# Attention scores of depth 64 in the two halves of the array, even heads beside odd heads

## The chip, the cores and the metric

The kernel runs on one core of a Trainium2 chip. The metric is the device time of one execution in microseconds. The engines are named as in the profile: PE is TensorE's matmul, PEld its weight load, DVE is VectorE, ACT is ScalarE, POOL is GpSimd, SP is SyncE, which here only issues DMA.

## The reference

One transformer block: multi-head self-attention over x of shape 16 x 512 x 128 with 16 heads of depth 8, a residual and a layer norm, then a mixture of 8 experts (the best two for each token, a capacity, a fallback) with a residual and a layer norm. What the change touches is this:

```python
qkv = jnp.einsum('bse,ef->bsf', x, w_qkv)
...
scores = jnp.einsum('bhsd,bhtd->bhst', q, k) * scale
attn = jax.nn.softmax(scores, axis=-1)
out = jnp.einsum('bhst,bhtd->bhsd', attn, v)
```

All of it is float32.

## The kernel before

**Scores from three parts.** q and k are split into three bf16 parts each (`PARTS`). All nine products of a part of q with a part of k stand under one another as rows of one operand: 9 x 8 = 72 rows (`QK_ROWS`). So a single bf16 matmul of depth 72 gives a score tile in float32 accuracy. The parts go through DRAM (`qk_rows`) and come back as `q_stack` and `k_stack`, 72 partitions, 16 heads, 512 positions, two buffers each.

**Two passes over the scores.** The softmax needs the maximum of each query before the exponential. Pass one (`score_max`, L340, matmul on L349) puts queries on the output's partitions, 128 queries by 512 keys, and DVE's `maximum` (L565) takes the negative maximum along the keys into `neg_max`. PE transposes the maxima (`t_max`), ACT and DVE split them into three bf16 parts (`max_part`), and SP writes these by DMA as rows 72 to 74 of `q_stack` (`rows`, L198), where `k_stack` holds ones. Pass two (`score_exp`, L353, matmul on L364) is of depth 75, has keys on the output's partitions, and gives the score less the maximum; ACT's `exps` (L444) writes the exponential to `probs`. `pv` (L375) multiplies it with v and a column of ones in four column strips of 32, one for each of the four heads of a group; the ones give the denominator.

**Units.** A batch is 16 units (`UNITS`): four groups of four heads, and in each group four tiles of 128 keys. In unit u PE issues four matmuls of pass two (heads 0 to 3 of the group) and four of pass one (the four query tiles of one head, 12 heads ahead, so that most are of the next batch), in the order written out by hand in `ORDER`: exp 0, max 0, exp 1, exp 2, max 1, exp 3, max 2, max 3. Then comes a task from the table `AT`, if the unit has one: `t_xT`, `t_qk` and `t_v` for later batches, `t_norm`, `t_outT` and `t_proj` to finish the output, `t_max` for the maxima. All tasks share the one bank `misc_ps`. Last is `pv` of unit u - 1.

**Banks.** PSUM has eight banks: three for the maxima (`max_ps`), three for the exponentials (`exp_ps`), one for `pv`, one for the tasks. Tile n goes to bank n % 3 and waits until the reader of tile n - 3 is done (`before_bank`, the semaphores `max_done` and `exp_done`). Each engine works its instructions off in the order in which they are written. The semaphores `scores_a` and `scores_b` tell DVE and ACT of a ready tile.

**Around the loop.** Batches 0, 1, 14 and 15 are written out, the others are a loop of two batches. Ahead of the loop the first 12 heads' maxima are made (48 tiles). SP's stream per batch is: the load of z, three row DMAs for the upper half of the heads, six stores of parts, two stack loads for the lower half, three row DMAs for the next batch's lower half, two stack loads for the upper half. DVE fills partitions 64 to 127 of `k_stack` with ones once per buffer (L614). After attention the feed-forward part follows in a block of its own.

Of the kernel before, what the change touches and what calls it, by code (L numbers as in the profile page):

```python
# [12 lines left out]
P = 128  # L13
# [7 lines left out]
ROWS = QK_ROWS + PARTS  # L21
HALF = H // 2
GROUP = 4
# [7 lines left out]
ORDER = (((0,), (0,)), ((1,), (1, 2)), ((2, 3), (3,)))  # L31
# [4 lines left out]
def attention(nc, ctx, block, x_dram, wqkv_dram, wout_dram, ident, ident_dram, z, moments, std, rstd, w_r, early_loads):  # L36
# [24 lines left out]
    neg_max = [sb(f"neg_max{i}", [P, HALF, ST], F32) for i in range(2)]  # L61
# [22 lines left out]
    k_ones_set = sem("k_ones_set")  # L84
# [42 lines left out]
    def head_for_maxima(b, c, u, known):  # L127

        if u < H - LEAD:
            return b, c, u + LEAD  # L130
        if known is None or known < BATCH - 1:
            return b + 1, 1 - c, u - (H - LEAD)
        return None

# [37 lines left out]
    def _(sp):  # L172
# [12 lines left out]
        def stack_load(b, c, half):  # L185

            sp.wait_ge(parts_out, 32 * PARTS * (b + 1))
            hs = slice(half * HALF, (half + 1) * HALF)
            for qk, stack in enumerate((q_stack[c], k_stack[c])):
                sp.dma_start(stack[0:QK_ROWS, hs, :].rearrange("p h s -> p (h s)"),  # L190
                             rows_dram[c, qk].rearrange("n m d h s -> (n m d) (h s)")[:, hs.start * S:hs.stop * S]
                             ).then_inc(stack_in[c][half], 16)

        def rows(b, c, half):

            sp.wait_ge(mpart3, 2 * b + half + 1)
            for n in range(PARTS):
                sp.dma_start(q_stack[c][QK_ROWS + n:QK_ROWS + n + 1, half * HALF:(half + 1) * HALF, :],  # L198
                               max_part[half][:, n, :]).then_inc(mrow_in[half], 16)

        for b in (0, 1):
            parts_to_dram(b, b)
            sp.wait_ge(k_ones_set, b + 1)
# [79 lines left out]
    def _(pe):  # L283
# [26 lines left out]
        def t_max(b, half, count):  # L310
# [3 lines left out]
            nc.tensor.transpose(misc_ps[0:HALF * ST, 0:P], neg_max[half][:, :, :].rearrange("p h t -> p (h t)"),  # L314
# [25 lines left out]
        def score_max(b, c, h, tiles=range(ST)):  # L340

            if h % HALF == 0 and 0 in tiles:
                pe.wait_ge(stack_in[c][h // HALF], 16 * (b - c) + 32)
            for t in tiles:

                n = ST * h + t
                if not isinstance(b, int) or b > 0 or n >= BANKS:
                    pe.wait_ge(max_done, TILES_B * b + before_bank(n))
                nc.tensor.matmul(max_ps[:, n % BANKS, :], q_stack[c][0:QK_ROWS, h, t * P:(t + 1) * P],  # L349
                                 k_stack[c][0:QK_ROWS, h, :], start=True, stop=True).then_inc(scores_a, 1)  # L350

        def score_exp(b, c, u, heads):

            g, t = u // ST, u % ST
            if u % (UNITS // 2) == 0 and 0 in heads:

                pe.wait_ge(mrow_in[u // (UNITS // 2)], 48 * b + 48)
            for j in heads:
                h = g * GROUP + j

                n = GROUP * u + j
                if not isinstance(b, int) or b > 0 or n >= BANKS:
                    pe.wait_ge(exp_done, TILES_B * b + before_bank(n))
                nc.tensor.matmul(exp_ps[:, n % BANKS, :], k_stack[c][0:ROWS, h, t * P:(t + 1) * P],  # L364
                                 q_stack[c][0:ROWS, h, :], start=True, stop=True).then_inc(scores_b, 1)
# [21 lines left out]
        for h in range(LEAD):  # L387
            score_max(0, 0, h)
            if h == HALF:
# [1078 lines left out]
```

## Time and profile before

| what | value |
|---|---|
| median of 3 runs | 1180.23 us (1176.9 to 1180.76) |
| profiled execution | 1184.51 us, its span 1182.8 us |
| PE busy | 1071.7 us (91% of the span) |
| DVE busy | 878.4 us (74%) |
| ACT busy | 756.3 us (64%) |
| POOL busy | 262.4 us (22%) |
| score loop | from 62.12 us to about 905 us |
| one batch | 52.1 us (the same stack load goes out at 427.25 and 479.36) |

The busy time of PE contains the latency of each matmul, and matmuls overlap: 1024 of them of about 0.38 us start 0.22 us apart where nothing holds them. So the share tells that PE always has something in flight, and the step between starts tells how full the array is. The granted clock of TensorE is 1.00 in most of the loop, which is 2.4 GHz; 0.5 is 1.2 GHz.

### The profile page before, as it was taken

Reading aid. Unit: us, or ns where it says so; the run is one execution under the profiler, and the core shown is the slowest. Engines: PE = TensorE matmul, PEld = TensorE weight load, DVE = VectorE, ACT = ScalarE, POOL = GpSimd, SP = SyncE. Lnnn points to the kernel's source line nnn. Section 1 sums busy time; section 2 is a strip of 40 time slices with the busy share of each in tenths; the row PEclk is TensorE's granted clock in tenths of the full one; section 3 lists DMA queues with packets and bytes.
Section 4 is the critical chain, followed back from the end, with each engine's and each line's share of the span. In section 5 each row is a group of like instructions: output and inputs, shape, how many; then the busy total and the mean of one; then the engine's idle time right before and its main releaser. Section 6 shows DMA issues by size and latency. Waiting matters only on the chain. (4 is left out here: it accounts for less than half of the span.)

```text
span 1182.8 us, 21523 instructions
## 1 busy us (share of the span) xinstructions
PE 1071.7 (91%) x6008; PEld 459.5 (39%) x6008; DVE 878.4 (74%) x1853; ACT 756.3 (64%) x1471; POOL 262.4 (22%) x225
## 2 busy tenths in 40 slices
PE   4899999999999999999999999999996997679970
PEld 1123333333333333343333334333322565567650
DVE  4878788887888787888888788888842569983116
ACT  2057778776877778687877878777775653124324
POOL 3101102020202012020202102020000013768655
PEclk9999999998999999999999999999998899889995
DMA  4704251433324151523424251432000830023246
GB/s 134 224 20 136 74 149 56 128 104 78 120 60 137 43 163 57 139 84 96 122 59 135 78 145 51 129 101 71 11 2 0 249 116 1 1 65 90 26 86 216
DMA packets 91672, 110.96 MB, mean 94 GB/s; under 512 B 10321, under 2 KB 80209, under 8 KB 86993
## 3 DMA queue, kind: packets, MB, share of 16 engines
q1 hardware_dynamic: 86608, 103.36, 30.7%
q0 software_dynamic: 4992, 6.82, 3.0%
q8 instruction: 25, 0.41, 0.1%
q14 instruction: 47, 0.38, 0.1%
HBM read 57.53 MB, written 51.84 MB: 92 GB/s over the span
## 5 line engine op out<-in xcount | busy, mean ns | idle before, releaser
L565 DVE TENSOR_REDUCE neg_max<-max_ps 128x1 f32<-128x512 f32 x1024 | 656.5, 682 | 157.8 <-PE max_ps L349 157.6
L444 ACT ACTIVATE probs<-exp_ps 128x512 f32<-128x512 f32 x1024 | 542.7, 604 | 204.4 <-PE exp_ps L364 193.4
L349 PE MATMUL max_ps<-k_stack,q_stack 72*128 72x512 bf16 x1024 | 362.7, 394 | 5.9 <-DMA k_stack<-qk_rows 5.1
L364 PE MATMUL exp_ps<-q_stack,k_stack 75*128 75x512 bf16 x1024 | 352.2, 386 | 10.2 <-ACT probs L444 10.2
L375 PE MATMUL pv_ps<-probs,v_ones 128*32 128x512 f32 x2048 | 275.5, 610 | 4.6 <-ACT out_raw L497 2.9
L364 PEld LDWEIGHTS exp_ps<-q_stack,k_stack 75*128 75x128 bf16 x1024 | 99.2, 98 | 372.7 <-ACT probs L444 287.3
L243 POOL TENSOR_TENSOR rest<-whole,part 128x512 f32<-128x512 f32 x32 | 36.9, 1153 | 580.0 <-ACT whole L459 580.0
L349 PEld LDWEIGHTS max_ps<-k_stack,q_stack 72*128 72x128 bf16 x1024 | 99.7, 97 | 96.1 <-DVE neg_max L565 30.9
L1135 ACT ACTIVATE hidden<-h_ps,fb_sb 128x512 f32<-128x512 f32 x64 | 43.7, 688 | 45.5 <-PE h_ps L981 45.5
L375 PEld LDWEIGHTS pv_ps<-probs,v_ones 128*32 128x32 f32 x2048 | 40.6, 108 | 79.1 <-ACT probs L444 32.6
L981 PE MATMUL h_ps<-x1T,fw_sb 128*128 128x512 f32 x128 | 66.6, 650 | 0.7 <-ACT x1T L1116 0.7
L995 PE MATMUL y_ps<-fw_sb,hidden 128*128 128x128 f32 x512 | 63.3, 281 | 1.5 <-ACT y_fb L1140 1.5
L995 PEld LDWEIGHTS y_ps<-fw_sb,hidden 128*128 128x128 f32 x512 | 61.6, 197 | 7.1 <-issue 6.2
L248 POOL TENSOR_TENSOR part<-rest,part 128x512 bf16<-128x512 f32 x32 | 36.9, 1156 | 83.1 <-ACT part L466 83.1
L258 POOL TENSOR_TENSOR z_stage<-z,attn_out 128x512 f32<-128x512 f32 x16 | 20.3, 1267 | 117.3 <-ACT attn_out L489 117.3
L1140 ACT COPY y_fb<-y_ps 128x512 f32<-128x512 f32 x16 | 9.4, 585 | 57.7 <-PE y_ps L995 57.7
L300 PE MATMUL misc_ps<-xT,w_qkv 128*128 128x512 f32 x64 | 36.9, 660 | 7.7 <-ACTq L461 6.3
L916 POOL DMA_INDIRECT sum_rows<-gathered,to_row x24 | 36.8, 1534 | 19.4 <-DMA sum_rows<-gathered,to_row 10.9
L928 POOL TENSOR_TENSOR gatheredT<-gatheredT,parts 128x1152 bf16<-128x1152 bf16 x8 | 33.4, 4179 | 28.2 <-DVE gatheredT L1331 28.2
L322 PE MATMUL misc_ps<-ident,out_raw 128*128 128x128 f32 x256 | 38.5, 272 | 0.7 <-ACT out_raw L497 0.7
L497 ACT COPY out_raw<-pv_ps 128x512 f32<-128x512 f32 x64 | 37.9, 592 | 1.2 <-PE pv_ps L375 1.2
L897 POOL TENSOR_TENSOR y_fb<-y_fb,fb_sb 128x512 f32<-128x512 f32 (+1 forms) x16 | 25.4, 1661 | 56.3 <-ACT y_fb L1140 56.3
(163 smaller groups left out, 844.8 us busy)
## 6 DMA issues: line engine op xcount, KB each, us to landing
qk_rows<-part SPq DMA_DIRECT2D x96, 384.0 KB, 3.9
q_stack<-qk_rows SPq DMA_DIRECT2D x32, 576.0 KB
k_stack<-qk_rows SPq DMA_DIRECT2D x32, 576.0 KB
x_stage<-in_L_attn_x POOLq DMA_DIRECT2D x16, 256.0 KB, 4.3
z<-in_L_attn_x SPq DMA_DIRECT2D x16, 256.0 KB, 8.3
x_rows<-z SPq DMA_DIRECT2D x16, 256.0 KB, 2.4
sum_rows<-z SPq DMA_DIRECT2D x16, 256.0 KB, 2.8
z<-sum_rows SPq DMA_DIRECT2D x16, 256.0 KB, 5.9
```

The lines of the kernel that those rows point to most:

```text
L243: nc.gpsimd.tensor_tensor(rest[qk][:, :], whole[qk][:, :], part[qk][:, 0, :], ALU.subtract).then_inc(rest_done, 1)
L248: nc.gpsimd.tensor_tensor(part[qk][:, 2, :], rest[qk][:, :], part[qk][:, 1, :], ALU.subtract).then_inc(parts_done, 1)
L322: last = nc.tensor.transpose(misc_ps[:, t * P:(t + 1) * P], out_raw[g % 2][:, t * P:(t + 1) * P], ident[:, :])
L349: nc.tensor.matmul(max_ps[:, n % BANKS, :], q_stack[c][0:QK_ROWS, h, t * P:(t + 1) * P], k_stack[c][0:QK_ROWS, h, :], start=True, stop=Tru ...
L364: nc.tensor.matmul(exp_ps[:, n % BANKS, :], k_stack[c][0:ROWS, h, t * P:(t + 1) * P], q_stack[c][0:ROWS, h, :], start=True, stop=True).the ...
L375: mm = nc.tensor.matmul(pv_ps[VW * j:VW * (j + 1), :], v_ones[v_slot][:, t, g * GROUP + j, :], probs[u % 2][:, j, :], start=(t == 0), stop ...
L444: nc.scalar.activation(probs[u % 2][:, j, :], exp_ps[:, n % BANKS, :], ACT.Exp, scale=SCALE).then_inc(exp_done, 1)
L497: nc.scalar.copy(out_raw[g % 2][:, :], pv_ps[:, :]).then_inc(raw_done, 1)
L565: nc.vector.tensor_reduce(neg_max[h // HALF][:, h % HALF, t:t + 1], max_ps[:, (ST * h + t) % BANKS, :], AX.X, ALU.max, negate=True).then_i ...
L981: nc.tensor.matmul(h_ps[:, f, :], fw1[:, f * P:(f + 1) * P], x1T[:, k, :], start=True, stop=True).then_inc(h_wr, 1)
L995: mm = nc.tensor.matmul(y_ps[:, t * P:(t + 1) * P], hidden[place(k) % 2][:, f, t * P:(t + 1) * P], fw2[:, f, :], start=(f == 0), stop=(f = ...
L1135: nc.scalar.activation(hidden[at % 2][:, f, 0:width], h_ps[:, f, 0:width], ACT.Gelu, bias=bias[:, f:f + 1]).then_inc(h_rd, 1)
```

## The change

Each pair of heads, one even and one odd, shares the 128 partitions: the even head's rows stand in partitions 0 to 63, the odd head's in 64 to 127. Of the 72 rows of a head the first 64 go to `q_main` and `k_main`, the other 8 to `q_tail` and `k_tail`, where the three rows of the maximum follow them. The rest of the tail is zero in `q_tail` and one in `k_tail`. A tile for the exponential is now two matmuls of depth 64 into one bank, main and tail, added up in PSUM. A tile for the maximum is the main matmul alone (the eight rows left out are the products of the last part with the last; the maximum only shifts the exponent). In a unit there are two chunks, each of two heads: main, main, tail, tail, then two maxima, one of an even and one of an odd head. Stack loads become eight DMAs where there were two, row DMAs six where there were three. The heads are sorted by parity in the weights on the host.

```diff
+RG = P // 2
+TAIL = QK_ROWS - RG
+PAIRS = H // 2
 HALF = H // 2
+HP = PAIRS // 2
...
-ORDER = (((0,), (0,)), ((1,), (1, 2)), ((2, 3), (3,)))
+FIRST = 0
...
-    q_stack = [sb(f"q_stack{i}", [P, H, S], BF16) for i in range(2)]
-    k_stack = [sb(f"k_stack{i}", [P, H, S], BF16) for i in range(2)]
+    q_main = [sb(f"q_main{i}", [P, PAIRS, S], BF16) for i in range(2)]
+    k_main = [sb(f"k_main{i}", [P, PAIRS, S], BF16) for i in range(2)]
+    q_tail = [sb(f"q_tail{i}", [P, PAIRS, S], BF16) for i in range(2)]
+    k_tail = [sb(f"k_tail{i}", [P, PAIRS, S], BF16) for i in range(2)]
...
-            return b, c, u + LEAD
+            return b, c, (u + LEAD) // 2
...
+    def rows_of(parity):
+        return slice(RG * parity, RG * parity + RG)
+
+    def parity_of(slot):
+        return FIRST if slot == 0 else 1 - FIRST
...
-            for qk, stack in enumerate((q_stack[c], k_stack[c])):
-                sp.dma_start(stack[0:QK_ROWS, hs, :].rearrange("p h s -> p (h s)"),
...
+            for qk, (main, tail) in enumerate(((q_main[c], q_tail[c]), (k_main[c], k_tail[c]))):
+                src = rows_dram[c, qk].rearrange("n m d h s -> (n m d) h s")
+                for parity in range(2):
+                    hs = slice(half * HALF + parity * HP, half * HALF + (parity + 1) * HP)
+                    ps_ = slice(half * HP, (half + 1) * HP)
+                    sp.dma_start(main[rows_of(parity), ps_, :], src[0:RG, hs, :]).then_inc(stack_in[c][half], 16)
+                    sp.dma_start(tail[RG * parity:RG * parity + TAIL, ps_, :], src[RG:QK_ROWS, hs, :]
+                                 ).then_inc(stack_in[c][half], 16)
...
+            for parity in range(2):
+                for n in range(PARTS):
+                    row = RG * parity + TAIL + n
+                    sp.dma_start(q_tail[c][row:row + 1, half * HP:(half + 1) * HP, :],
+                                 max_part[half][HP * ST * parity:HP * ST * (parity + 1), n, :]).then_inc(mrow_in[half], 16)
...
+        def score_max(b, c, pair, t, slot):
+
+            n = 2 * (ST * pair + t) + slot
+            if not isinstance(b, int) or b > 0 or n >= BANKS:
+                pe.wait_ge(max_done, TILES_B * b + before_bank(n))
+            rows = rows_of(parity_of(slot))
+            nc.tensor.matmul(max_ps[:, n % BANKS, :], q_main[c][rows, pair, t * P:(t + 1) * P],
+                             k_main[c][rows, pair, :], start=True, stop=True).then_inc(scores_a, 1)
+
+        def score_exp(b, c, u, j):
 
             g, t = u // ST, u % ST
...
+            n = GROUP * u + j
+            if not isinstance(b, int) or b > 0 or n >= BANKS:
+                pe.wait_ge(exp_done, TILES_B * b + before_bank(n))
+            nc.tensor.matmul(exp_ps[:, n % BANKS, :], k_main[c][rows_of(j % 2), 2 * g + j // 2, t * P:(t + 1) * P],
+                             q_main[c][rows_of(j % 2), 2 * g + j // 2, :], start=True, stop=False)
+
+        def score_tail(b, c, u, j):
+
+            g, t = u // ST, u % ST
+            n = GROUP * u + j
+            if u % (UNITS // 2) == 0 and j == 0:
+
+                pe.wait_ge(mrow_in[u // (UNITS // 2)], 96 * b + 96)
+            nc.tensor.matmul(exp_ps[:, n % BANKS, :], k_tail[c][rows_of(j % 2), 2 * g + j // 2, t * P:(t + 1) * P],
+                             q_tail[c][rows_of(j % 2), 2 * g + j // 2, :], start=False, stop=True).then_inc(scores_b, 1)
...
+        for pair in range(LEAD // 2):
+            if pair % HP == 0:
+                stacks_ready(0, 0, pair // HP)
+            for t in range(ST):
+                for slot in range(2):
+                    score_max(0, 0, pair, t, slot)
+            if pair == HP:
                 t_max(0, 0, PRO - 1)
...
-                for tiles, heads in ORDER:
-                    score_exp(b, c, u, heads)
-                    if ahead is not None:
-                        score_max(*ahead, tiles)
+                ahead = maxima_for(b, c, u, known)
+                if ahead is not None and ahead[2] % HP == 0 and u % 2 == 0:
+                    stacks_ready(ahead[0], ahead[1], ahead[2] // HP)
+                for i in range(GROUP // 2):
+                    t = u % 2 * 2 + i
+                    score_exp(b, c, u, 2 * i)
+                    score_exp(b, c, u, 2 * i + 1)
+                    score_tail(b, c, u, 2 * i)
+                    score_tail(b, c, u, 2 * i + 1)
+                    for slot in range(2):
+                        if ahead is not None:
+                            score_max(*ahead, t, slot)
...
-            nc.vector.memset(k_stack[b][64:P, :, :], 1.0).then_inc(k_ones_set, 1)
+            nc.vector.memset(q_tail[b][:, :, :], 0.0).then_inc(tails_set, 1)
+            nc.vector.memset(k_tail[b][:, :, :], 1.0).then_inc(tails_set, 1)
...
+    by_parity = np.arange(H).reshape(2, HP, 2).swapaxes(1, 2).reshape(H)
+    arrays["L0_attn_w_qkv"] = np.concatenate([w_qkv[:, 0:2][:, :, by_parity].swapaxes(2, 3).reshape(E, 2 * E),
```

DVE's maxima, the wait of the first one in a half and the counts of the semaphores follow the new order of tiles.

## Rows read from the trace of the kernel before

**Rows 1.** Windows: two stretches of the attention part, all engines

```profile
870.00:905.00 35.00, 29.55 (x180) 8.41 (x182) 4.88 (x21) 27.79 (x55) 2.54 (x2) 1.00 0.01 1
400.00:452.00 52.00, 51.87 (x303) 19.57 (x302) 43.68 (x87) 40.39 (x80) 7.78 (x7) 1.00 0.37 102
```

**Rows 2.** Grouped instructions: busy us, mean ns, idle before, over the span

```profile
L565 DVE TENSOR_REDUCE neg_max<-max_ps 128x1 f32<-128x512 f32 x1024 | 656.5, 682 | 157.8 <-PE max_ps L349 157.6
L444 ACT ACTIVATE probs<-exp_ps 128x512 f32<-128x512 f32 x1024 | 542.7, 604 | 204.4 <-PE exp_ps L364 193.4 <-issue 5.3 <-ACT whole L459 4.9
L349 PE MATMUL max_ps<-k_stack,q_stack 72*128 72x512 bf16 x1024 | 362.7, 394 | 5.9 <-DMA k_stack<-qk_rows 5.1 <-DVE neg_max L565 0.7
...
L375 PE MATMUL pv_ps<-probs,v_ones 128*32 128x512 f32 x2048 | 275.5, 610 | 4.6 <-ACT out_raw L497 2.9
```

**Rows 3.** Timeline, a unit without task: start us, us, engine, line, operation

```profile
413.78 0.39 PE L364 MATMUL exp_ps<-q_stack,k_stack 75*128 75x512 bf16 x1
...
414.01 0.38 PE L349 MATMUL max_ps<-k_stack,q_stack 72*128 72x512 bf16 x1
...
414.21 0.60 ACT L444 ACTIVATE probs<-exp_ps 128x512 f32<-128x512 f32 x1 [0.65 <-PE exp_ps L364]
414.23 0.59 PE L364 MATMUL exp_ps<-q_stack,k_stack 75*128 75x512 bf16 x2
414.43 2.54 DVE L565 TENSOR_REDUCE neg_max<-max_ps 128x1 f32<-128x512 f32 x4 [1.16 <-PE max_ps L349]
...
414.86 0.10 PEld L364 LDWEIGHTS exp_ps<-q_stack,k_stack 75*128 75x128 bf16 x1 [0.31 <-ACT probs L444]
414.88 0.38 PE L364 MATMUL exp_ps<-q_stack,k_stack 75*128 75x512 bf16 x1
...
414.96 0.30 PEld L349 LDWEIGHTS max_ps<-k_stack,q_stack 72*128 72x128 bf16 x2
415.10 0.59 PE L349 MATMUL max_ps<-k_stack,q_stack 72*128 72x512 bf16 x2
...
415.62 1.06 PE L375 MATMUL pv_ps<-probs,v_ones 128*32 128x512 f32 x8
...
416.62 0.39 PE L364 MATMUL exp_ps<-q_stack,k_stack 75*128 75x512 bf16 x1
```

**Rows 4.** Timeline, the following unit, with a transposition as its task

```profile
417.94 0.59 PE L349 MATMUL max_ps<-k_stack,q_stack 72*128 72x512 bf16 x2
...
418.37 0.60 PE L322 MATMUL misc_ps<-ident,out_raw 128*128 128x128 f32 x4
...
418.90 1.07 PE L375 MATMUL pv_ps<-probs,v_ones 128*32 128x512 f32 x8
```

**Rows 5.** Timeline, one of the last 12 units, which have no maxima

```profile
882.80 0.82 PE L364 MATMUL exp_ps<-q_stack,k_stack 75*128 75x512 bf16 x3
...
883.94 0.39 PE L364 MATMUL exp_ps<-q_stack,k_stack 75*128 75x512 bf16 x1 [0.32 <-ACT probs L444]
...
884.26 1.07 PE L375 MATMUL pv_ps<-probs,v_ones 128*32 128x512 f32 x8
```

**Rows 6.** Timeline, end of the prologue

```profile
56.31 1.93 SPq L198 DMA_DIRECT2D q_stack<-max_part  x3
...
62.12 0.63 PE L364 MATMUL exp_ps<-q_stack,k_stack 75*128 75x512 bf16 x1
```

**Rows 7.** SP's issues in one batch, and landing of the maxima rows

```profile
432.18 1.78 SPq L198 DMA_DIRECT2D q_stack<-max_part  x3
437.78 0.30 SPq L190 DMA_DIRECT2D q_stack<-qk_rows  x1
...
q_stack<-max_part SPq DMA_DIRECT2D x3, 8.0 KB, 3.0
```

**Rows 8.** Timeline of PE after its longest stall inside the loop

```profile
386.48 0.39 PE L364 MATMUL exp_ps<-q_stack,k_stack 75*128 75x512 bf16 x1 [1.77 <-ACT probs L444]
...
387.23 1.84 PE L375 MATMUL pv_ps<-probs,v_ones 128*32 128x512 f32 x8
```

More of the change, by code:

```diff
@@ L313, in t_max @@
             misc_turn(count)
-            nc.tensor.transpose(misc_ps[0:HALF * ST, 0:P], neg_max[half][:, :, :].rearrange("p h t -> p (h t)"),
+            nc.tensor.transpose(misc_ps[0:HALF * ST, 0:P], neg_max[half][:, :, :, :].rearrange("p a q t -> p (a q t)"),
                                 ident[:, :]).then_inc(misc_wr, 1)
@@ L338, in t_proj @@
             last.then_inc(misc_wr, 1)
[L340 to L350, printed above, removed]
@@ L352, in score_exp, with stacks_ready @@
-        def score_exp(b, c, u, heads):
-            g, t = u // ST, u % ST
[L355 to L365, printed above, removed]
+        def stacks_ready(b, c, half):
+            pe.wait_ge(stack_in[c][half], 64 * (b - c) + 128)
@@ L476, in e_max @@
             if not isinstance(b, int) or b >= 1:
-                act.wait_ge(mrow_in[half], 48 * b)
+                act.wait_ge(mrow_in[half], 96 * b)
             nc.scalar.copy(max_part[half][:, 0, :], misc_ps[0:HALF * ST, 0:P]).then_inc(mpart1, 1)
@@ L559, in _, with maximum @@
     def _(dve):
-        def maximum(b, h, t):
-            dve.wait_ge(scores_a, 64 * b + 4 * h + t + 1)
-            if h % HALF == 0 and t == 0 and (not isinstance(b, int) or b >= 1):
-                dve.wait_ge(mpart1, 2 * b - 1 + h // HALF)
-            nc.vector.tensor_reduce(neg_max[h // HALF][:, h % HALF, t:t + 1], max_ps[:, (ST * h + t) % BANKS, :], AX.X, ALU.max,
-                                    negate=True).then_inc(max_done, 1)
+        def maximum(b, pair, t, slot):
+            n = 2 * (ST * pair + t) + slot
+            dve.wait_ge(scores_a, TILES_B * b + n + 1)
+            if pair % HP == 0 and t == 0 and slot == 0 and (not isinstance(b, int) or b >= 1):
+                dve.wait_ge(mpart1, 2 * b - 1 + pair // HP)
+            nc.vector.tensor_reduce(neg_max[pair // HP][:, parity_of(slot), pair % HP, t:t + 1], max_ps[:, n % BANKS, :],
+                                    AX.X, ALU.max, negate=True).then_inc(max_done, 1)
         def max_rest1(b, half):
@@ L613, in _ @@
         for b in (0, 1):
-            nc.vector.memset(k_stack[b][64:P, :, :], 1.0).then_inc(k_ones_set, 1)
+            nc.vector.memset(q_tail[b][:, :, :], 0.0).then_inc(tails_set, 1)
+            nc.vector.memset(k_tail[b][:, :, :], 1.0).then_inc(tails_set, 1)
         nc.vector.memset(eps_col[:, :, 0:1], 0.0)
         nc.vector.memset(eps_col[:, :, 1:2], EPS)
-        for h in range(LEAD):
-            for t in range(ST):
-                maximum(0, h, t)
-            if h == HALF:
+        for pair in range(LEAD // 2):
+            for n in range(2 * ST):
+                maximum(0, pair, n // 2, n % 2)
+            if pair == HP:
                 max_rest1(0, 0)
@@ L634, in body @@
                     dve.wait_ge(stats_done, b)
-                ahead = head_for_maxima(b, c, u, known)
+                ahead = maxima_for(b, c, u, known)
                 for t in range(ST):
                     if ahead is not None:
-                        maximum(ahead[0], ahead[2], t)
+                        maximum(ahead[0], ahead[2], u % 2 * 2 + t // 2, t % 2)
                     if before.startswith("norm") and t == 0:
```

22 lines of the change are left out of this document (5 added, 17 removed).

## The prediction

> **What bounds the kernel now.** I read the windows first. In a batch of the attention part PE is busy 51.87 of 52 us, DVE 43.68, ACT 40.39 [rows 1], so TensorE is the engine to look at, and DVE has about 16% to spare. The grouped instructions say what a unit costs: 1024 maxima at 682 ns on DVE, 1024 exponentials at 604 ns on ACT, 1024 score matmuls for the maxima and as many for the exponentials, and 2048 products with v, whose 610 ns lie on top of one another (275.5 us busy for 2048, 134 ns each) [rows 2]. A unit is four score tiles to exponentiate, four to maximise, a misc task or none, and the product with v of the unit before. There are 256 units, 244 of them with maxima (976 of 1024; the first 48 stand ahead of the loop).
>
> The timeline of one unit without a misc task shows the chain [rows 3]. Call the matmuls for the exponentials E0 to E3, those for the maxima M0 to M3, and count from E0 at 413.78. M0 starts at 0.23, E1 at 0.45, E2 at 0.66 (of the pair that takes 0.59, the second begins 0.38 before its end), M1 one step later, E3 at 1.10, M2 at 1.32, M3 at 1.53, pv at 1.84, the next E0 at 2.84. The step is 0.22. So PE looks full; but E3 is also exactly on time for something else. With three banks it needs the bank of E0, which ACT gives back: the exponential starts 0.43 after E0, takes 0.60, and E3's weight load follows 0.05 after its end, its matmul 0.07 after. The order written by hand puts five slots between E0 and E3, 1.08 us, just what E0, exponential and release need. In the last 12 units, without maxima, that wait shows bare: E3 at 1.14 although PE is through with the others at 0.66, and PE sits idle [rows 5]. A unit therefore has a fixed chain: E0, exponential, E3, what stands behind E3, pv.
>
> **The change part by part.**
>
> *Fewer array slots, if the halves run at once.* The score of an exponential becomes a main and a tail matmul of depth 64, that of a maximum one matmul of depth 64. Four of each were 8 slots; now it is 12 matmuls, 6 slots of 0.22 if even and odd heads run together in the two halves, 12 if not. No row of before shows two row halves at once. The nearest is the product with v, four column strips: eight matmuls of about 0.6 us pass in 1.06 [rows 3]. Bounds: 0.22 for a pair, or 0.44. I take 0.22, since these rows show strips of the array working at once.
>
> *The chain gets one slot longer ahead of the exponential.* ACT may start only after the tail T0, which is behind E0 and E1 and in E0's half, so one slot after E0: exponential at 0.22 + 0.43 = 0.65, ended at 1.25, E3 at 1.32 instead of 1.10. PE gets there early: E0E1, T0T1, M0M1 and E2 are 0.88, so it stands still for 0.44. The slots that the pairing saves are before E3, where they become idle time. Behind E3's wait, in order, are T2, T3, M2, M3, the misc task, pv and the next unit. E3, T3 and M3 are all in the odd half, so they follow one another: T3 at 1.54, M3 at 1.76, pv at M3 + 0.31 = 2.07. Before it was also two matmuls between E3 and pv. Unit: 3.06 instead of 2.84, +0.22. Units with a misc task shift alike, since task and pv stand behind M3. 244 x 0.22 = 53.7 us.
>
> M3 also needs the first maximum: M0M1 at 0.44, DVE starts 0.42 later (as 414.43 after 414.01), ends at 0.86 + 0.68 = 1.54, release 0.08: 1.62, ahead of 1.76, so DVE is not the end of it. Late next are the maxima of M2 and M3, 0.22 later in a unit 0.22 longer.
>
> *The last 12 units.* There E3 is followed by pv at 0.32 [rows 5]. Now the exponential starts one slot later and T3 stands between E3 and pv: +0.44. 12 x 0.44 = 5.3 us.
>
> *A third way of using the array.* From M3 to pv it takes 0.31, from the last of four transposes to pv 0.20, where the step of each is 0.22 and 0.11 (418.37 to 418.97 for four of 272 ns, so the last starts at 418.70) [rows 3, 4]. Both times 0.09 more than the step: what going over to four strips costs. Between M3 (418.15, the second of its pair) and the first transpose it takes 0.22, no more than the step, both using the whole array [rows 4]. With halves there is a change there too, in every unit with a misc task, behind M3, where nothing hides it. Tasks in units: 16 x 12 less 11 that the first and last batches lack, 181. Bounds: 0 (as between kinds that share a mode) and 0.09. I take 0.09, as at both changes the rows show: 16.3 us. The Trainium skill, "TensorEngine Tiling (Array Packing)", Key Properties, says that changing the tiling mode drains the engine, halves included; the rows agree for the strips, with 0.09, and none shows halves. By that rule the 16 us are due; without it the sum would be 1246.
>
> *Weights.* 12 loads instead of 8. They cost nothing now since they run under matmuls that fill the same rows: two at 414.96, 0.30 in all, while the matmuls from 414.88 on stream [rows 3]. If halves lost that cover, T0, T3 and M3 would each wait 0.10. Bounds 0 and 0.30 per unit; I take 0, as the rows show, and put the other among the rivals.
>
> *DMA and SP.* Per batch the stack loads become 16 instead of 4, the maxima rows 12 instead of 6, same bytes. Three row DMAs take 1.78 us to issue [rows 7]; six take 3.6, so the last goes out 1.8 later. They start at 432.18, and the batch's last score ended before 437.78, when the half of the load that waits for it went out; a landing takes 3.0 [rows 7]. 435.8 + 3.0 = 438.8 is just in time for the next T0, which comes after the pv behind that last score, in a batch that also lasts longer. Cost 0, at most 1 us per batch. The 12 more load issues lie where SP waits. In the prologue the transposition of the first maxima stands behind 40 tiles instead of 36, 4 x 0.60 = 2.4, and the rows take 1.9 longer: their issue started at 56.31, took 1.93, and E0 came at 62.12 [rows 6]. From 58.24 + 2.4 + 1.9 and a landing of 3.0, T0 comes at 65.5 instead of one slot after E0, at some 62.5: +3.0 us. The four fills of the tails write as many elements per lane as the two fills before: 0.
>
> **Sum.** 53.7 + 5.3 + 16.3 + 3.0 = 78.3 us on the profiled 1184.5 (span 1182.8 and 1.7 around it): 1263. The profiled run is 4.3 above the median of the runs, 1180.2, so the runs should show **1258**.
>
> **The rivals.** *No overlap of the halves.* T0 at 0.44, exponential 0.87 to 1.47, E3 1.54, then T2, T3, M2, M3 one by one, M3 at 2.40, pv at 2.71: unit 3.71, +0.87. 256 x 0.87 + 16 + 3 = 242: 1422. For it: no row shows row halves at once. Against: the strips of pv.
>
> *Weights not loaded under a matmul of the same half.* 0.30 in 244 units, 0.20 in 12: 76 on top, 1334. The Trainium skill, "TensorE: Matmul & The Clock Gate", Part 3, says that weight loads overlap with matmuls in flight only where the row group differs; the trace speaks against it, the loads at 414.96 run under matmuls over all rows.
>
> *The clock falls to 1.2 GHz* because PE idles in each unit. After a stall of 1.77 pv took 1.84 instead of 1.06 [rows 8]. All of the 3.06 but ACT's 0.67 is then stretched by 1.84 / 1.06 = 1.74, and so are the tasks, 0.41 on average (52 / 16 = 3.25 less 2.84): +1.8, +0.3 and the +0.22, 256 x 2.3 = 590: 1770. Against: in the last 12 units E3 waits in each, PE is busy 29.55 of 35.00 us, and the granted clock stays 1.00 [rows 1, 5].
>
> *Faster.* If E3 did not wait, six slots, 0.09 and pv's 1.00 would make a unit of 2.40, and DVE at 84% of 3.25 allows 2.73 on average: 244 x 0.44 less 16, about 1090. It decides from the point where bank E0 is back by the third pair, at 0.66; the rows give 1.32. That holds only if ACT ran with another bank to spare, which three banks don't give.
>
> *No change:* the longer chain and the switches would have to lie in waits that PE has today; the rows show none at E3 in a full unit.
>
> **How the numbers follow.** Forecast 0.64, weights 0.13, no overlap 0.12, clock 0.04, faster 0.05, no change 0.02. Likeliest own range 1228 (no switch cost, E0 to exponential 0.05 shorter, no prologue loss) to 1285 (rows late by 1 us per batch, first loads 3 us slower). For 8 in 10 it reaches on over the weights and a partly overlapping pair: 1228 to 1345. A difference of 0.3%, 3.5 us, is about what can be told from none. Slower 0.93, same 0.02, faster 0.05.
>
> **What would show it.** In the profile after: even and odd matmuls starting within 0.1 of each other; exponential 0 at 0.65 after E0; PE idle about 0.44 before E3, released by ACT; M3 to pv 0.31, score to transpose 0.31 instead of 0.22; a plain unit of 3.06; clock 1.00; T0 at units 0 and 8 not waiting for DMA. PE's idle time before the score matmuls should become some 100 us. Wrong if pairs start 0.22 apart (no overlap), if steps in one half are 0.32 (weights), or if E3 starts before 1.2.

## The result, and the profile after

The changed kernel takes 1270.3 us (median of 4 runs, 1268.6 to 1271.5) against 1180.5 for the kernel before beside it: 1.077 times as long, with a 95% interval of 1.074 to 1.079. The prediction said 1258, slower. The profiled execution takes 1270.5 us, its span 1268.8, so +86.0 us of span were to be accounted for and 78.3 had been worked out.

In the profile after, L375 is the main matmul of an exponential's score, L385 its tail, L366 the score for a maximum, L396 the product with v, L476 the exponential on ACT and L598 the maximum on DVE. The page's busy times, and the queue that brings instructions:

```profile
PE 1083.9 (85%) x7032; PEld 424.8 (33%) x7032; DVE 868.5 (68%) x1855; ACT 774.7 (61%) x1471; POOL 262.3 (21%) x225
...
q8 instruction: 73, 1.20, 0.4%
```

The grouped instructions that answer to [rows 2]:

```profile
L598 DVE TENSOR_REDUCE neg_max<-max_ps 128x1 f32<-128x512 f32 x1024 | 649.5, 681 | 251.2 <-PE max_ps L366 251.0
L476 ACT ACTIVATE probs<-exp_ps 128x512 f32<-128x512 f32 x1024 | 557.9, 600 | 269.1 <-PE exp_ps L385 268.6
L375 PE MATMUL exp_ps<-q_main,k_main 64*128 64x512 bf16 x1024 | 300.2, 390 | 84.4 <-ACT probs L476 70.8 <-issue 13.6
...
L385 PE MATMUL exp_ps<-q_tail,k_tail 64*128 64x512 bf16 x1024 | 255.9, 385 | 1.2 <-DMA q_tail<-max_part 1.2
```

One exponential and one maximum last as long as before (600 and 681 ns). What is new is idle time: PE waits 70.8 us for the exponential ahead of main matmuls, and DVE waits 93 us longer for PE and ACT 75 us longer than in [rows 2]. The windows that answer to [rows 1] say the same by stretch:

```profile
440.00:498.00 58.00, 53.74 (x375) 18.21 (x373) 44.28 (x90) 42.38 (x82) 8.59 (x8) 1.00 0.35 93
954.00:990.00 36.00, 29.23 (x203) 7.72 (x201) 3.65 (x18) 25.73 (x49) 2.54 (x2) 1.00 0.01 1
```

In the first stretch PE was busy in 51.87 of 52 us and is now in 53.74 of 58, at a granted clock of 1.00; the second lies in the last 12 units. The timeline of a unit without a misc task, which answers to [rows 3]:

```profile
446.45 0.39 PE L375 MATMUL exp_ps<-q_main,k_main 64*128 64x512 bf16 x2
446.46 0.10 PEld L385 LDWEIGHTS exp_ps<-q_tail,k_tail 64*128 64x128 bf16 x2
446.68 0.38 PE L385 MATMUL exp_ps<-q_tail,k_tail 64*128 64x512 bf16 x2
...
446.89 0.38 PE L366 MATMUL max_ps<-k_main,q_main 64*128 64x512 bf16 x2
...
447.09 0.60 ACT L476 ACTIVATE probs<-exp_ps 128x512 f32<-128x512 f32 x1 [0.86 <-PE exp_ps L385]
447.11 0.38 PE L375 MATMUL exp_ps<-q_main,k_main 64*128 64x512 bf16 x1
...
447.74 0.39 PE L375 MATMUL exp_ps<-q_main,k_main 64*128 64x512 bf16 x1 [0.26 <-ACT probs L476]
447.75 0.60 PE L385 MATMUL exp_ps<-q_tail,k_tail 64*128 64x512 bf16 x2
...
447.97 0.59 PE L366 MATMUL max_ps<-k_main,q_main 64*128 64x512 bf16 x2
...
448.49 1.07 PE L396 MATMUL pv_ps<-probs,v_ones 128*32 128x512 f32 x8
...
449.49 0.40 PE L375 MATMUL exp_ps<-q_main,k_main 64*128 64x512 bf16 x2
```

Two matmuls in one row lasting together 0.39, as long as one (0.38 to 0.39), are a pair that runs at once in the two halves. Counted from E0 at 446.45: T0T1 at 0.23, M0M1 at 0.44, exponential at 0.64 (0.60 long), E2 at 0.66, and then nothing until E3 at 1.29, which ACT releases. Behind E3 come T2 and, 0.22 later, T3, then M2 and M3, and pv at 2.04. The unit lasts 3.04.

The same unit with a transposition (L338) and one with a q product (L316), both on PE alone; the first answers to [rows 4]:

```profile
451.01 0.59 PE L366 MATMUL max_ps<-k_main,q_main 64*128 64x512 bf16 x2
451.53 0.66 PE L338 MATMUL misc_ps<-ident,out_raw 128*128 128x128 f32 x4
452.11 1.07 PE L396 MATMUL pv_ps<-probs,v_ones 128*32 128x512 f32 x8
```

```profile
435.66 0.59 PE L366 MATMUL max_ps<-k_main,q_main 64*128 64x512 bf16 x2
436.18 1.13 PE L316 MATMUL misc_ps<-xT,w_qkv 128*128 128x512 f32 x2
437.24 1.06 PE L396 MATMUL pv_ps<-probs,v_ones 128*32 128x512 f32 x8
```

The q product in the kernel before, on PE:

```profile
403.97 0.59 PE L349 MATMUL max_ps<-k_stack,q_stack 72*128 72x512 bf16 x2
404.40 1.02 PE L300 MATMUL misc_ps<-xT,w_qkv 128*128 128x512 f32 x2
405.35 1.06 PE L375 MATMUL pv_ps<-probs,v_ones 128*32 128x512 f32 x8
```

From the last score (0.38 before the end of its pair) to the task it is 0.31 in both, where it was 0.22. But the task itself has also become longer, which the prediction did not have: from the first transposition to pv 0.58 instead of 0.53 [rows 4], from the q product to pv 1.06 instead of 0.95.

One of the last 12 units (answers to [rows 5]) and the end of a turn of the loop over batches, both on PE:

```profile
968.75 0.39 PE L375 MATMUL exp_ps<-q_main,k_main 64*128 64x512 bf16 x1 [0.53 <-ACT probs L476]
968.75 0.60 PE L385 MATMUL exp_ps<-q_tail,k_tail 64*128 64x512 bf16 x2
969.28 1.06 PE L396 MATMUL pv_ps<-probs,v_ones 128*32 128x512 f32 x8
970.28 0.39 PE L375 MATMUL exp_ps<-q_main,k_main 64*128 64x512 bf16 x2
```

```profile
410.76 1.06 PE L396 MATMUL pv_ps<-probs,v_ones 128*32 128x512 f32 x8
414.61 0.73 PE L375 MATMUL exp_ps<-q_main,k_main 64*128 64x512 bf16 x2 [2.78 <-issue]
```

The second fence was not expected: at the end of five turns of the loop, after the last pv of the second batch, PE stands 2.4 to 3.0 us and waits for nothing that the profile shows ("issue"). Here the next pair takes 0.73, at a granted clock of 0.50. The instruction queue brought 73 packets and 1.20 MB in this execution, where it brought 25 and 0.41 in the kernel before. Between 300 and 780 us, inside the loop, it brought 37 packets, and none in the kernel before.

**Account of the span.** Between the first and the last unit of the score loop lie 87.5 us more than before, everywhere else 1.5 less. Plain units: 3.04 against 2.84 in 244 units, 48.8. The last 12: 2.88 against 2.46, 5.0. Units with a task, beyond that shift: 92 units with transpositions at 0.14, 31 with the transposition of the maxima at 0.10, 58 with products at 0.19, together 27. Ends of turns: unit 15 lasts 5.5 to 6.1 in five of the turns (+13.9), while the two units after it exceed their usual time by less than before (-4.9), net 9.0. The first two units of the first batch exceed theirs by 1.4 less. These parts come to 88.4, 0.9 more than the whole.

### The profile page after: what moved, and what is told of

Its sections match the earlier page's. It is cut to its first block and busy times, and to the rows that moved or that the text cites. A ratio compares the mean times of both kernels' runs of the same rounds, so it can differ in the third digit from the quotient of the medians.

```text
span 1268.8 us, 23854 instructions
## 1 busy us (share of the span) xinstructions
PE 1083.9 (85%) x7032; PEld 424.8 (33%) x7032; DVE 868.5 (68%) x1855; ACT 774.7 (61%) x1471; POOL 262.3 (21%) x225
## 5 line engine op out<-in xcount | busy, mean ns | idle before, releaser
L598 DVE TENSOR_REDUCE neg_max<-max_ps 128x1 f32<-128x512 f32 x1024 | 649.5, 681 | 251.2 <-PE max_ps L366 251.0
L476 ACT ACTIVATE probs<-exp_ps 128x512 f32<-128x512 f32 x1024 | 557.9, 600 | 269.1 <-PE exp_ps L385 268.6
L375 PE MATMUL exp_ps<-q_main,k_main 64*128 64x512 bf16 x1024 | 300.2, 390 | 84.4 <-ACT probs L476 70.8
L396 PE MATMUL pv_ps<-probs,v_ones 128*32 128x512 f32 x2048 | 275.4, 610 | 4.1 <-ACT out_raw L529 2.3
L366 PE MATMUL max_ps<-k_main,q_main 64*128 64x512 bf16 x1024 | 269.4, 392 | 6.8 <-DMA k_tail<-qk_rows 5.6
L385 PE MATMUL exp_ps<-q_tail,k_tail 64*128 64x512 bf16 x1024 | 255.9, 385 | 1.2 <-DMA q_tail<-max_part 1.2
L375 PEld LDWEIGHTS exp_ps<-q_main,k_main 64*128 64x128 bf16 x1024 | 73.6, 93 | 456.2 <-ACT probs L476 383.1
L366 PEld LDWEIGHTS max_ps<-k_main,q_main 64*128 64x128 bf16 x1024 | 75.7, 94 | 93.7 <-DVE neg_max L598 33.1
L396 PEld LDWEIGHTS pv_ps<-probs,v_ones 128*32 128x32 f32 x2048 | 40.7, 108 | 79.2 <-ACT probs L476 35.5
L385 PEld LDWEIGHTS exp_ps<-q_tail,k_tail 64*128 64x128 bf16 x1024 | 53.2, 95 | 2.2 <-DMA q_tail<-max_part 2.1
L316 PE MATMUL misc_ps<-xT,w_qkv 128*128 128x512 f32 x64 | 39.8, 706 | 7.7 <-ACTq L493 6.3
L338 PE MATMUL misc_ps<-ident,out_raw 128*128 128x128 f32 x256 | 42.0, 286 | 0.7 <-ACT out_raw L529 0.7
```

The lines of the kernel that those rows point to most:

```text
L316: nc.tensor.matmul(misc_ps[:, :], w_qkv[:, qk * E:(qk + 1) * E], xT[c][:, :], start=True, stop=True).then_inc(misc_wr, 1)
L338: last = nc.tensor.transpose(misc_ps[:, t * P:(t + 1) * P], out_raw[g % 2][:, t * P:(t + 1) * P], ident[:, :])
L366: nc.tensor.matmul(max_ps[:, n % BANKS, :], q_main[c][rows, pair, t * P:(t + 1) * P], k_main[c][rows, pair, :], start=True, stop=True).the ...
L375: nc.tensor.matmul(exp_ps[:, n % BANKS, :], k_main[c][rows_of(j % 2), 2 * g + j // 2, t * P:(t + 1) * P], q_main[c][rows_of(j % 2), 2 * g ...
L385: nc.tensor.matmul(exp_ps[:, n % BANKS, :], k_tail[c][rows_of(j % 2), 2 * g + j // 2, t * P:(t + 1) * P], q_tail[c][rows_of(j % 2), 2 * g ...
L396: mm = nc.tensor.matmul(pv_ps[VW * j:VW * (j + 1), :], v_ones[v_slot][:, t, g * GROUP + j, :], probs[u % 2][:, j, :], start=(t == 0), stop ...
```

## The experiments

Each was run beside the kernel before on the same chip; ratios are to that kernel.

**e1_spread: the same twelve matmuls in another order.** Theory: the loss is the longer chain E0, T0, exponential, E3, and can be undone by spreading E, M and T so that little stands behind E3. Rival: depth 64 itself is dear.

```diff
-FIRST = 0
+FIRST = 1
...
-                for i in range(GROUP // 2):
...
+                for j in range(GROUP):
+                    score_exp(b, c, u, j)
+                    if ahead is not None:
+                        score_max(*ahead, u % 2 * 2 + j // 2, j % 2)
+                    score_tail(b, c, u, j)
```

> The changed kernel with the same twelve score matmuls in a unit, in another order: exp 0, max 0, tail 0, exp 1, max 1, tail 1 and so on, the first maximum of a chunk from the odd head, so that each stands beside a matmul in the other half. Behind E3 there is only T3 then. Theory (the chain E0, T0, exponential, E3, what stands behind E3, pv sets a unit): E3 still at 1.29, T3 at 1.51, pv at 1.82, a plain unit 2.82 instead of 3.04; 244 x 0.22 = 54 us less than the changed kernel's 1270: 1217. Rival (the number of slots in the array sets the time, six pairs in both orders): no difference, 1270. Rival (the halves only overlap where the two matmuls are of one kind): slower than 1270.

Measured: 1221.7 us, ratio 1.034 (1.031 to 1.038); of the 90 us, 49 are gone. On PE, a plain unit:

```profile
422.61 0.39 PE L375 MATMUL exp_ps<-q_main,k_main 64*128 64x512 bf16 x1
...
423.90 0.39 PE L375 MATMUL exp_ps<-q_main,k_main 64*128 64x512 bf16 x1
424.01 0.38 PE L366 MATMUL max_ps<-k_main,q_main 64*128 64x512 bf16 x1
424.13 0.38 PE L385 MATMUL exp_ps<-q_tail,k_tail 64*128 64x512 bf16 x1
424.43 1.07 PE L396 MATMUL pv_ps<-probs,v_ones 128*32 128x512 f32 x8
425.43 0.39 PE L375 MATMUL exp_ps<-q_main,k_main 64*128 64x512 bf16 x1
```

E3 still starts 1.29 after E0, but pv follows it after 0.53 instead of 0.75, and the unit is 2.82. The wait ahead of E3 and what stands behind it make the time, not the depth. A plain unit is now as short as in the kernel before (2.84); what is left of the loss lies in the units with a task, the last 12 units and the ends of turns.

**e2_spread_pv_mid and e3_pv_mid: pv into the idle time.** Theory: the time ahead of E3 is free, so a pv put there costs nothing behind E3. Rival: the time is not there, or the switches eat it. e2 has e1's order, e3 that of the change. Both also copy pv's result one unit earlier on ACT.

```diff
+                    if j == 1:
+                        if u > 0:
+                            pv(b, c, u - 1)
...
-                if u > 0:
-                    pv(b, c, u - 1)
```

(In e3 the condition is `i == 0`, after the first chunk.)

> As the spread order, and pv of the unit before stands behind the second tail instead of at the unit's end; ACT's copy of pv's bank stands one unit earlier in its stream. Theory (PE is idle before E3 because of the bank): pv's 1.0 us fills that wait, a unit without task takes about 2.4 to 2.8, one with a task about 3.1 to 3.5, on average 3.1 instead of 3.55 in the changed kernel and 3.25 in the one before: about 1160. Rival (slots and changes of mode set the time): two changes of mode more in each unit with a task, 181 x 0.2 = 36 us more than the spread order, 1250 or over.

> The changed kernel in its own order of matmuls, with pv of the unit before between the two chunks, and ACT's copy of pv's bank one unit earlier. Theory (0.4 us of idle PE before E3 is what the change costs): E2 and E3 come at 1.75 with their bank long free; what binds then is the next unit's E1, which needs exponential 2; about 3.2 for a unit on average instead of 3.55: 1180, between 1165 and 1200. Rival (slots and changes of mode): 1288 or over.

Measured: e2 1184.6 (ten runs, 1180 to 1195), ratio 1.003 (1.001 to 1.006); e3 1200.0, ratio 1.015 (1.012 to 1.019). Both give back most of the loss, so the idle time can be filled; but e2 missed its 1160 by 24 us and e3 came out at the top of its range. PE at the start of a batch of e2:

```profile
437.67 0.39 PE L375 MATMUL exp_ps<-q_main,k_main 64*128 64x512 bf16 x1 [0.96 <-ACT probs L473]
...
439.82 0.60 PE L385 MATMUL exp_ps<-q_tail,k_tail 64*128 64x512 bf16 x1 [1.66 <-DMA q_tail<-max_part]
```

Two waits at a batch's edge. The first E0 waits 0.96 for an exponential: 64 tiles on three banks leave one over, so the last tile of a batch and the first of the next use the same bank. Ten of the sixteen batches have this wait. Then T0 waits 1.66 for the maxima rows. Only five batches have that, for 0.42 to 2.08, and the page has the sum, 6.3:

```profile
L385 PE MATMUL exp_ps<-q_tail,k_tail 64*128 64x512 bf16 x1024 | 326.0, 384 | 6.3 <-DMA q_tail<-max_part 6.3
```

Five batches begin behind the stall at a turn's end instead, 14.1 us in all. With pv out of the way, these are what is late next. The trace of e2 is of its slowest execution, 1194.7.

**e7_rows_first: the rows ahead of the stack load.** Theory: that DMA wait, taken for one in every batch, is what e2 lost. In SP's order the rows went out behind a load that waits for scores. The kernel is e2 with this edit (the cut shows it against the changed kernel):

```diff
-                sp.wait_ge(scores_b, TILES_B * b + TILES_B // 2)
-                stack_load(b + 2, c, 0)
             if known is None or known < BATCH - 1:
                 rows(b + 1, 1 - c, 0)
             if known is None or known < BATCH - 2:
+                sp.wait_ge(scores_b, TILES_B * b + TILES_B // 2)
+                stack_load(b + 2, c, 0)
```

> The spread order with pv in the middle, and on SP's queue the six row DMAs of the next batch's maxima ahead of the eight stack loads instead of behind them. Theory: the 24 us that the run with pv in the middle took over its expectation are T0 at each batch's start, which waited about 2 us for the last row (issued at 436.02 behind the loads, landed at 439.77, T0 at 439.82); the rows can go out at 430.8 and land at about 437: 16 x 1.3 to 2 us less, and fewer stretches at 1.2 GHz behind the wait: 1158, between 1150 and 1166, faster than the kernel before by 1 to 2.5%. Rival (the loss lies in ACT's order and the loop's end): 1180 or over.

Measured: 1189.2, ratio 1.007 (1.005 to 1.010), so no gain: the theory fell. Behind the first batch the DMA wait is gone: the median unit 0 of a batch went from 3.94 to 2.65, its mean from 3.74 to 3.28. But there were only 6.3 us of it in e2, in five batches, where the expectation had 16 x 1.3 to 2. And the five stalls at the ends of turns grew from 2.7 to 2.9 us each to 3.9 to 4.2, from 14.1 to 19.9 in all, which takes it all back (unit 15, where the stall lies, went from 4.15 to 4.54 on average). Why they grew was not tried, and the two traces don't show why e7 is 4.7 slower than e2 by the medians.

**e4_no_tail: what the tails cost.** The tail matmuls go; main matmuls end the score.

```diff
-                             q_main[c][rows_of(j % 2), 2 * g + j // 2, :], start=True, stop=False)
+                             q_main[c][rows_of(j % 2), 2 * g + j // 2, :], start=True, stop=True).then_inc(scores_b, 1)
...
-                    score_tail(b, c, u, 2 * i)
-                    score_tail(b, c, u, 2 * i + 1)
```

> The changed kernel without the tail matmuls: the exponentials lack eight of the 72 product rows and the maximum, so the output is another; loads, rows and all other work stay. A unit has four pair slots, and as many PE instructions as in the kernel before. Theory (chain): the exponential starts one slot earlier, 0.22, and a slot falls away behind E3, but M3 then waits for the first maximum (0.64 + 0.68 + 0.08 = 1.40): M3 at 1.40, pv at 1.71, a plain unit 2.71, 0.33 less than the changed kernel, about 81 us in 244 units; 1180 with the stalls at the loop's end gone too. These stalls (3 us ahead of each second batch in the changed kernel) should go, and the instruction queue should fetch 0.4 MB instead of 1.2, if they come from a loop body of PE that has grown too long. Rival (slots set the time): two slots of 0.22 in 256 units, 110 us less, 1160. Rival for the stalls (they come from SP's longer stream): they stay.

Measured: 1172.3, ratio 0.993 (0.990 to 0.996): between the two, nearer the theory. On PE, from E0 to the next E0:

```profile
404.92 0.39 PE L375 MATMUL exp_ps<-q_main,k_main 64*128 64x512 bf16 x2
...
405.99 0.39 PE L375 MATMUL exp_ps<-q_main,k_main 64*128 64x512 bf16 x1 [0.26 <-ACT probs L464]
406.10 0.59 PE L366 MATMUL max_ps<-k_main,q_main 64*128 64x512 bf16 x2
406.62 1.06 PE L386 MATMUL pv_ps<-probs,v_ones 128*32 128x512 f32 x8
407.62 0.52 PE L375 MATMUL exp_ps<-q_main,k_main 64*128 64x512 bf16 x2
```

E3 starts at 1.07: one slot earlier than with tails (1.29), as the chain says, and still after a wait. M3, the second of the pair at 406.10, follows at 1.39, where the expectation had it (1.40). The unit is 2.70, although its scores fill only four slots, 0.88, and pv 1.00: with half the slots of the kernel before a unit is 0.14 shorter and no more. And with four matmuls fewer per unit no unit 15 is longer than 2.7, and the instruction queue is back at 0.41 MB.

**e6_before_max64: the price of a change of halves.** The kernel before, with only the maxima's matmuls cut to the first 64 rows, so that every change between L349 and L364 is one between half and whole array.

```diff
-                nc.tensor.matmul(max_ps[:, n % BANKS, :], q_stack[c][0:QK_ROWS, h, t * P:(t + 1) * P],
-                                 k_stack[c][0:QK_ROWS, h, :], start=True, stop=True).then_inc(scores_a, 1)
+                nc.tensor.matmul(max_ps[:, n % BANKS, :], q_stack[c][0:64, h, t * P:(t + 1) * P],
+                                 k_stack[c][0:64, h, :], start=True, stop=True).then_inc(scores_a, 1)
```

> The kernel before, with only the matmul for the maxima cut to the first 64 of its 72 rows (the products of the last parts are left out of the maximum), all in the lower half of the array, the exponentials' matmuls of depth 75 as they were. So PE changes its mode five times more in a unit among the score matmuls, and once more ahead of a task. Theory (a change of mode shows the whole weight load of the first matmul behind it, 0.10 for a score, 0.10 to 0.19 for a task): unit without task about 3.3 instead of 2.84, 244 x 0.47 + 181 x 0.14 = 140 us: 1320. Rival (the cost is a fixed drain only ahead of the column strips): no change, 1180.

Measured: 1350.4, ratio 1.143 (1.137 to 1.148). On PE:

```profile
450.95 0.39 PE L364 MATMUL exp_ps<-q_stack,k_stack 75*128 75x512 bf16 x1
451.27 0.39 PE L349 MATMUL max_ps<-k_stack,q_stack 64*128 64x512 bf16 x1
451.60 0.60 PE L364 MATMUL exp_ps<-q_stack,k_stack 75*128 75x512 bf16 x2
452.13 0.39 PE L349 MATMUL max_ps<-k_stack,q_stack 64*128 64x512 bf16 x1
```

Every step to the other kind is 0.32 to 0.33 instead of 0.22: 0.10 for each change. A plain unit lasts 3.35 instead of 2.84 (five changes), this one with a transposition 3.94 instead of 3.28 (a sixth, into the task). That is the price expected for a change. A batch of the loop takes 61.8 where it took 52.1 undisturbed, nearly 150 of the 170 us. The rest comes from three batches that took 74.8, 82.5 and 67.5, 39 us more than three at 61.8; the kernel before loses some 16 in its own stalls. In the second of these, by windows:

```profile
720.00:740.00 20.00, 20.00 (x52) 3.20 (x51) 7.37 (x14) 9.17 (x17) 1.14 (x1) 0.50 0.01 1
```

The granted clock is 0.50, the level of 1.2 GHz, and a unit with a transposition takes 7.00, though PE is busy throughout. The trace has this clock from 699.9 to 744.3; just ahead of it PE had waited 1.08 for an exponential.

**e5_before_pv_mid: the same place for pv without the change.** Control for e2 and e3: if a pv in the middle is good by itself, the kernel before gains too.

```diff
-                for tiles, heads in ORDER:
+                for n, (tiles, heads) in enumerate(ORDER):
...
+                    if n == 1:
+                        if u > 0:
+                            pv(b, c, u - 1)
```

> The kernel before with pv of the unit before placed between max 1 and exp 3, and ACT's copy of pv's bank one unit earlier, as in the two runs with pv in the middle. Theory: in the kernel before the array is full up to E3 and nothing waits for the bank, so pv in the middle fills no gap and adds a change of mode (0.1) in every unit that has a task, and waits for ACT at the copies of pv's bank: 1207, between 1190 and 1220. Rival (pv in the middle is good by itself, with whole or half array): 1120 or less.

Measured: 1218.2, ratio 1.032 (1.029 to 1.036). It loses, as expected, but not through the added change of mode that was expected: the array goes over to pv's strips and back once in a unit wherever pv stands, and ten of the sixteen units last as long as before (2.84 plain). The loss, 2.9 of a batch, lies in the other six. In units 1, 5, 9 and 13 (0.24 to 0.68 each) ACT copies pv's bank ahead of the exponentials, and PE waits for them, here in unit 9 behind a copy of 0.58:

```profile
428.25 0.88 PE L364 MATMUL exp_ps<-q_stack,k_stack 75*128 75x512 bf16 x2 [0.23 <-ACT probs L445]
```

In units 4 and 15 (0.69 and 0.42) a maximum and an exponential wait for the last tile of a batch, as in e2. A full PE has no gap that pv could fill to pay for this.

**e8_before_unrolled and e9_after_unrolled: the stalls at the ends of turns.** Theory: the loop body of PE has become too long, and its instructions are fetched again. The loop over pairs of batches is written out, in both kernels.

```diff
-        with engine.Fori(1, BATCH // 2 - 1) as i:
+        for i in range(1, BATCH // 2 - 1):
             for c in (0, 1):
```

> The kernel before with the loop over batches 2 to 13 written out for every engine, nothing else changed. Theory: its PE loop body is fetched once and stays (0.4 MB on the instruction queue, none during the loop), so only the stalls of other engines at each loop end go, 12 us in the trace: 1168, between 1165 and 1178. Rival (a long stream without a loop costs PE fetch stalls): 1181 or over. It is the control for the next run.

> The changed kernel with the loop over batches 2 to 13 written out for every engine, nothing else changed. Theory: the change made PE's loop body too long to stay, so that PE waits about 3 us for instructions at a loop's end; together with the stalls behind it 22 us in the trace: 1248, and 80 us over the kernel before with its loop written out too, so about 10 of the 90 us are the longer code. Rival (those 3 us have another cause): 1258 to 1270, 90 us over the control.

Measured: e8 1181.1, ratio 1.001 (1.000 to 1.003); e9 1261.8, ratio 1.070 (1.068 to 1.073). Neither reached its number (1168 and 1248), and e8 came out where its rival stood, because writing the loop out has a price of its own. In e9, PE and ACT at the start of a plain unit:

```profile
410.48 0.39 PE L375 MATMUL exp_ps<-q_main,k_main 64*128 64x512 bf16 x2
...
411.18 2.17 ACT L476 ACTIVATE probs<-exp_ps 128x512 f32<-128x512 f32 x4 [0.93 <-PE exp_ps L385]
```

The exponential starts 0.70 after E0 where the loop has 0.64, and a plain unit is 3.10. In e8 a plain unit went from 2.84 to 2.89. Batch 1, which both kernels have written out from the start, shows 2.89 and 3.10 as well. The stalls are gone: no unit 15 of e9 is longer than 3.10. And the difference between the two kernels is 81 us instead of 90: about 9 us of the change are its longer loop body, as the 9.0 of the account.

**e10_all and e11_before_all: everything found, with halves and without.** e10 has e7 (halves spread, pv in the middle, rows first), the loop written out, and the banks shifted by one in odd batches, so that the last tile of one batch and the first of the next don't meet. e11 has the same on top of e5, so with whole-array scores.

```diff
+    def bank(c, n):
+        return (n + c) % BANKS
...
-            nc.tensor.matmul(max_ps[:, n % BANKS, :], q_main[c][rows, pair, t * P:(t + 1) * P],
+            nc.tensor.matmul(max_ps[:, bank(c, n), :], q_main[c][rows, pair, t * P:(t + 1) * P],
```

> The spread order with pv in the middle and the row DMAs ahead of the stack loads, with two more edits: the loop is written out, and odd batches use the banks shifted by one, (n + c) % 3, so that tile 0 of an odd batch doesn't need the bank of tile 63 of the batch before. Theory: what kept the kernels with pv in the middle from 1150 is the start of each batch, where the first exponential and, four units later, the first maximum wait for the very last tile (1.15 + 0.46 us), and the loop's end (28 us in all): 1189 - 28 - 13 = 1148, between 1140 and 1165, faster than the kernel before by 2 to 3%. Rival (ACT's order sets the units now): 1175 or over.

> The control for the kernel that beat both: the kernel before, scores of depth 72 and 75 in the whole array, with the other edits of that kernel (pv in the middle, row DMAs ahead of the stack loads, banks shifted by one in odd batches, loop written out). Theory (only the halves leave a gap before E3 that pv can fill): the 1218 of the kernel before with pv in the middle less about 0.4 + 0.4 us at each batch's start, 13 us, the written-out loop giving nothing: 1205, slower than the kernel before by 1.5 to 3%. Rival (these edits are good with any scores): 1150 or less.

Measured: e10 1142.7, ratio 0.969 (0.967 to 0.971), faster than both kernels; e11 1186.9, ratio 1.006 (1.004 to 1.009), no faster than the kernel before, though 18 below its 1205: against e5 the edits at the edges of batches and turns gave 31 us, not 13. One stretch of e10 by windows, and the middle of a unit on PE:

```profile
400.00:450.00 50.00, 49.25 (x364) 14.81 (x364) 43.26 (x86) 41.18 (x80) 7.21 (x7) 1.00 0.42 107
```

```profile
425.23 0.38 PE L390 MATMUL exp_ps<-q_tail,k_tail 64*128 64x512 bf16 x1
425.53 1.06 PE L401 MATMUL pv_ps<-probs,v_ones 128*32 128x512 f32 x8
426.53 0.39 PE L380 MATMUL exp_ps<-q_main,k_main 64*128 64x512 bf16 x1
```

PE is busy in 49.25 of 50 us, and after pv, E2 (426.53) starts without a wait: bank and exponential come back while pv runs. A batch of the loop takes 50.1 and 50.9 in turn (once 51.2), where those of e7 took 52.0 to 55.3. e11's takes 53.6. The plain unit 8 lasts 2.54 in e10 and 2.84 in e11, so 0.30 of the two slots, 0.44, that the pairing saves and the change itself leaves idle are now won. On average over a batch it is 0.19 per unit, which fits the change of mode that tasks behind scores in halves pay for. How the gain of e10 over e7 divides between banks and written-out loop was not tried apart.

## Why the prediction was right, step by step

*Fewer array slots, if the halves run at once*: right. A pair starts within 0.01 and passes in the 0.22 of one matmul; e10 against e11 shows the saved slots as time, 0.30 in plain unit 8 and 44 us in all.

*The chain gets one slot longer ahead of the exponential*: right, and shown by e1 (same matmuls, E3 still at 1.29, less behind it, 49 us gone) and e4 (without T0, E3 one slot earlier). Predicted 3.06 for a plain unit, measured 3.04: the exponential at 0.64 instead of 0.65, and E3 at 1.29 instead of 1.32. 48.8 us for 53.7. DVE was not the end, as said.

*The last 12 units*: 5.0 us for 5.3.

*A third way of using the array*: the mechanism was right, the term mis-sized: 27 us for 16.3. The gap ahead of the task is 0.31, as predicted; what failed is the 0.09 per task, which took only that gap. The whole price is 0.10 (one transposition), 0.14 (four) and 0.19 (products), the rest of it inside the task. In the groups of weight loads these three kinds average 94, 141 and 197 to 203 ns; that a change of mode costs the first weight load, which is no longer covered, fits this but was not tried by itself. e6 shows that it is the change from half to whole array that costs, with 0.10 at each. The Trainium skill, "TensorEngine Tiling (Array Packing)", Key Properties, says that a change of tiling mode drains the engine; e6, with its 0.10, agrees for halves, where the trace of before could show a price for strips only. Whether the engine drains or only the load stands bare, no run tells apart.

*Weights*: right at 0. The tails' loads at 446.46 start 0.01 after the main matmuls of the same halves, and the step stays 0.22. So the rival of 1334 fell; the sentence in "TensorE: Matmul & The Clock Gate", Part 3, of the Trainium skill, that loads overlap only where the row group differs, does not hold here.

*DMA and SP*: nothing per batch, as said; T0 waits 1.2 us for rows in the whole loop. That is the first T0 of all. The +3.0 of the prologue did not come: the loop begins at 62.2, against 62.1 before [rows 6], and with that 1.2 in them the first two units still exceed their usual time by 1.4 less than before.

Not in the sum at all: some 9 us at the ends of the turns, from a loop body that PE fetches again. Four more matmuls per unit, with their weight loads, were costed as work of the array, not as code. Together, -4.9 for the chain, -0.3 for the last units, +10.7 for the switches, +9.0 for the code, -4.4 for the prologue with the first two units, and -1.5 outside the loop make, but for the 0.9 of the account, the 8 between 78.3 and 86.0. So the mechanism was right, but that the total came this near is in part luck: 20 us too little were offset by 11 too much.

Three sums of the prediction need a word. Without the switches its 1263 becomes 1246, but the forecast, which stands 4.3 lower, 1242. And by the terms that it names, its own likeliest range runs from some 1226 to 1277, not from 1228 to 1285. None of this touches the forecast.

The idle time ahead of score matmuls, predicted at some 100 us, is 84.4, of which 70.8 are the wait of E3: 0.26 per plain unit, since the page counts it from the end of E2 and not from its slot.

What stays open: why a written-out loop starts its exponentials 0.06 later, and why unit 15 of e10 lasts 2.41 and 3.04 in turn.

## What to carry to other kernels

Before you count the slots that a change saves, find the chain through the ring of buffers (here E0, exponential, bank back, E3): what is saved ahead of the wait becomes idle time, and every instruction added behind it is paid for in full. Such a gap is worth something only once other work stands in it, as the product with v does in e2 and e10, and then the waits at the batch's edge come up next. Count added instructions as code too, and price a change of array mode by the gap and by the task behind it.

## What was not expected of the hardware

A loop body of PE that is longer by four matmuls and four weight loads in each of its 32 units is fetched anew at each turn: 1.20 MB of instructions instead of 0.41, and stalls of 2.4 to 3.0 us at five ends of turns, with a granted clock of 0.50 for 3.4 to 6.8 us around four of them. The kernel before has such a dip at two of its ends of turns. Fetching alone doesn't stall PE: e9 brings 0.92 MB and has no such wait. With the loop written out, the exponentials start 0.06 later after E0 in both kernels (0.49 instead of 0.43, 0.70 instead of 0.64). And in e6 PE ran at 0.50 of its clock for 44 us inside the loop while it was busy in all of them, behind a wait of 1.08; the rival of a falling clock, which the change itself shows only for a moment at the ends of turns, is real.
